# Reordered call lists of the four engines in a fused decoder layer (fewer changes of TensorE's tile shape)

### What does this kernel compute?

```python
x = _layernorm(x + attn(x))      # x: 32 x 256 x 256
x = _layernorm(x + xattn(x, ctx_1024, mask))
x = _layernorm(x + ffn(x))

# attn
q, k, v = x @ W_Q, x @ W_K, x @ W_V          # 16 heads, 8 groups
scores = where(causal_mask, -1000000.0, q k^T / sqrt(64))
out = einsum(softmax(scores) v, W_out) + b_out
# xattn
xn = layer_norm(x, ln_w, ln_b)
sim = (xn @ Wq * SCALE) k^T + where(valid, 0.0, -10000.0)
out = (softmax(sim) * valid) v @ Wout
# ffn
h = silu(x @ wg.T) * (x @ wu.T)
out = h @ wd.T
```

### What was edited?

The lists of calls of TensorE, ScalarE, VectorE and GpSimd are put in another order, and with them the tables `GEN_ITEMS`, `MASKED`, `EXPS`, `HIGHS` and `LOWS`, from which the semaphore counts come. No call is added, dropped or given other arguments. TensorE's list changes the shape of the array's tile 63 times, where it was 73. Of the four calls of `warm`, the one before `t4.fill("fFFN0")` now stands before `t5.fill("fFFN0")`, and the one after `t4.fill("fFFN2")` now stands behind the last product. At the end of VectorE's list the moments of the second half come ahead of the scaling of the first half's rows. The diff, cut to its core:

```diff
--- before.py
+++ after.py
@@ -40,56 +40,56 @@
...
-SPARE_FROM = 75
+SPARE_FROM = 73
...
-HIGHS = (0, 1, 2, 3, 4, 5, 6, 8, 7, 9, 11, 10, 13, 12, 14, 15, 16)
-LOWS = (0, 1, 2, 3, 4, 5, 6, 7, 8, 9, 13, 12, 14, 15, 16)
+HIGHS = (0, 1, 2, 3, 4, 5, 6, 9, 7, 8, 11, 10, 13, 12, 14, 15, 16)
+LOWS = (1, 2, 0, 3, 4, 5, 6, 7, 9, 8, 12, 13, 14, 15, 16)
 LOWS_BY_POOL = (11, 10)
...
@@ -919,221 +919,220 @@
             tm1.fill("nQ0")
             tm1.fill("nK0")
             t0.scores(0)
+            t0.fill("aQ1")
             t0.fill("aK1")
-            t0.fill("aQ1")
             t0.fill("aQ2")
             t0.scores(1)
             t0.transposed("a", 0)
+            t0.fill("aQ3")
             t0.fill("aXK")
+            t0.scores(2)
+            t0.transposed("a", 1)
             t0.fill("aV1")
-            t0.transposed("a", 1)
             t0.fill("aV0")
+            t0.scores(3)
+            t0.values("a", 0)
+            t0.values("a", 1)
+            t0.transposed("a", 2)
+            t0.fill("nK0")
+            t1.fill("aK1")
+            t0.transposed("a", 3)
+            t0.fill("nQ0")
+            t1.fill("aQ1")
             t1.fill("aXK")
-            t0.scores(2)
-            t0.fill("aQ3")
-            t0.values("a", 0)
-            t0.transposed("a", 2)
-            t0.scores(3)
-            t0.values("a", 1)
-            t0.transposed("a", 3)
+            t0.transposed("a", 4)
             t0.values("a", 2)
             t0.values("a", 3)
-            t0.fill("nK0")
-            t0.fill("nQ0")
-            t0.transposed("a", 4)
-            t1.fill("aQ1")
             t1.scores(0)
             t0.transposed("a", 5)
             t1.fill("aQ2")
+            t1.fill("aQ3")
+            t1.transposed("o", 6)
             t0.values("a", 4)
             t0.values("a", 5)
             t1.scores(1)
-            t1.transposed("o", 6)
-            t1.fill("aK1")
-            t1.fill("aQ3")
             t1.transposed("o", 7)
+            t1.fill("aV0")
             t1.fill("aV1")
+            t1.transposed("a", 0)
             t1.values("o", 6)
             t1.values("o", 7)
             t1.scores(2)
-            t1.transposed("a", 0)
-            t1.fill("aV0")
...
+                t4.fill("oXQ0")
                 t4.fill("oXQ1")
-                t4.fill("oXQ0")
+                t4.fill("oSIM00")
                 t4.fill("oSIM01")
-                t4.fill("oSIM00")
-                t3.warm(4, 10)
                 t4.fill("fT3")
                 t4.fill("oXV")
                 t4.fill("fFFN1", low)
-                t3.warm(4, 1)
                 t4.fill("fFFN0", low)
                 t4.fill("fFFN2", low)
-                t3.warm(4, 16)
+                t3.warm(4, 10)
                 t4.fill("oT201")
                 t4.fill("oT200")
                 t4.fill("fFFN3", low)
                 t4.fill("fFFN4", low)
+                t4.fill("oT210")
                 t4.fill("oT211")
-                t4.fill("oT210")
                 t4.fill("fFFN5", low)
...
@@ -1148,10 +1147,8 @@
                 t5.more("fDOWN1", 4, low)
                 t5.more("fDOWN1", 5, low)
                 t5.fill("fDOWN1", low)
+                t3.warm(4, 16)
                 t3.warm(4, 17)
-
-
-
 
             for bank, value in turns[1].read("oEXACT"):
                 pe.wait_ge(gen_read[bank], value)
...
@@ -1352,297 +1349,297 @@
             tm1.fill("nK0")
             split_high(3)
             split_high(4)
-            t0.exps(0, 1)
-            t0.fill("aK1")
             t0.exps(0, 0)
             t0.fill("aQ1")
             split_high(5)
+            t0.exps(0, 1)
+            t0.exps(1, 0)
+            t0.fill("aK1")
             t0.fill("aQ2")
-            t0.exps(1, 0)
-            t1.split_context()
+            split_high(6)
+            t0.probs_out("a", 0, 0)
             t0.exps(1, 1)
-            t0.probs_out("a", 0, 0)
             t0.probs_out("a", 0, 1)
-            t0.fill("aXK")
-            split_high(6)
-            t0.fill("aV1")
-            t0.exps(2, 0)
-            t0.exps(2, 1)
-            t0.fill("aV0")
-            split_high(8)
-            t0.exps(3, 0)
-            split_high(7)
-            t0.probs_out("a", 1, 1)
-            t0.probs_out("a", 1, 0)
             t0.fill("aQ3")
             t0.exps(3, 1)
+            t0.fill("aXK")
+            split_high(9)
+            t0.exps(2, 1)
+            t0.probs_out("a", 1, 1)
+            t0.exps(2, 0)
+            t0.probs_out("a", 1, 0)
+            t0.fill("aV1")
+            t0.fill("aV0")
+            t0.split_x()
+            t0.exps(4, 1)
+            t0.exps(3, 0)
+            t0.z_high_out("a", 0)
+            t0.exps(4, 0)
             t0.probs_out("a", 2, 1)
             t0.probs_out("a", 2, 0)
-            t1.fill("aXK")
-            t0.exps(4, 1)
-            t0.z_high_out("a", 0)
+            t0.exps(5, 1)
+            t0.fill("nK0")
+            t0.exps(5, 0)
...
@@ -1999,208 +1996,208 @@
                 .then_inc(xT_low.sem, 1)
             dve.wait_ge(pool_set.sem, SETS)
             tm1, t0, t1, t2, t3, t4, t5 = turns_with(turn)
-            split_low(0)
             split_low(1)
             split_low(2)
+            split_low(0)
+            split_low(3)
             t0.masked(0, 0)
+            split_low(4)
             t0.masked(0, 1)
-            split_low(3)
+            t0.masked(1, 1)
             t0.masked(1, 0)
-            split_low(4)
-            t0.masked(1, 1)
             t0.probabilities(0)
             split_low(5)
-            t0.masked(2, 0)
+            t0.masked(3, 0)
             t0.masked(3, 1)
             t0.masked(2, 1)
+            t0.masked(2, 0)
             t0.probabilities(1)
-            t0.masked(3, 0)
             split_low(6)
-            t0.probabilities(2)
-            t0.masked(4, 1)
             t0.masked(5, 0)
             t0.masked(4, 0)
             t0.masked(5, 1)
+            t0.masked(4, 1)
+            t0.probabilities(2)
             t0.probabilities(3)
+            t0.probabilities(4)
+            t0.masked(6, 0)
             t0.z_low_out("a", 0)
...
@@ -2257,8 +2254,8 @@
             t5.fill("fDOWN0")
             t5.moments_3(0)
             t5.fill("fDOWN1")
+            t5.moments_3(1)
             t5.y(0)
-            t5.moments_3(1)
             t5.y(1)
 
         @block.gpsimd
...
```

More of the change, by code:

```diff
@@ L958, in _ @@
             t1.scores(2)
-            t1.transposed("a", 0)
-            t1.fill("aV0")
             t1.transposed("a", 1)
+            t1.fill("oOUT0")
             t1.fill("oOUT1")
-            t1.fill("oOUT0")
-            t1.transposed("a", 2)
+            t1.scores(3)
             t1.values("a", 0)
             t1.values("a", 1)
-            t1.scores(3)
+            t1.transposed("a", 2)
+            t1.fill("nK0")
+            t1.fill("oXV")
             t1.transposed("a", 3)
-            t1.fill("oXV")
             t1.fill("nQ0")
-            t1.fill("nK0")
+            t1.fill("oT11")
+            t1.transposed("a", 4)
+            t1.fill("oT10")
             t1.values("a", 2)
             t1.values("a", 3)
-            t1.fill("oT10")
-            t1.fill("oT11")
             t2.scores(0)
-            t1.transposed("a", 4)
+            t1.transposed("a", 5)
             t2.fill("aQ1")
-            t1.transposed("a", 5)
             t1.fill("oXQ1")
@@ L993, in _ @@
             t2.transposed("a", 0)
+            t2.fill("aK1")
+            t2.fill("aV1")
             t2.fill("aV0")
-            t2.fill("aQ2")
-            t2.fill("aV1")
-            t2.transposed("a", 1)
+            t2.scores(2)
             t1.fill("oT200")
             t1.fill("oT201")
-            t2.scores(2)
+            t2.transposed("a", 1)
+            t1.fill("oT211")
             t1.fill("oT210")
-            t1.fill("oT211")
             t2.values("a", 0)
+            t1.fill("oXPV0")
             t2.values("a", 1)
-            t1.fill("oXPV0")
             t1.fill("oXPV1")
@@ L1020, in _ @@
-            t2.fill("oT10")
+            t1.fill("oEXACT")
+            t2.transposed("a", 4)
+            t2.fill("oXQ0")
             t3.scores(0)
[L1022 to L1027, removed]
-            def from_ffn_on(low):
-                t2.fill("oSIM00")
+            t2.fill("oSIM00")
+            def from_ffn_on(low):
+                t2.fill("fT3")
+                t2.transposed("a", 5)
+                t2.fill("oXQ1")
+                t3.fill("aQ1")
+                t2.fill("fFFN0", low)
+                t2.fill("fFFN1", low)
@@ L1031, in from_ffn_on @@
                 t3.transposed("o", 6)
-                t2.fill("fT3")
+                t3.scores(1)
                 t2.values("a", 4)
                 t2.values("a", 5)
-                t2.fill("fFFN0", low)
-                t2.fill("fFFN1", low)
-                t3.scores(1)
+                t2.fill("oSIM01")
                 t3.transposed("o", 7)
-                t2.fill("oSIM01")
-                t3.values("o", 6)
-                t2.fill("aXK")
```

(204 more changed lines are left out.)

351 lines of the change are left out of this document (152 added, 199 removed), and 74 rows, old and new, of tables (EXPS, GEN_ITEMS, MASKED).

### What does the profiler show before the change?

The page is one execution under the profiler, slowest core; times in us unless marked ns, Lnnn a source line. Parts: engine busy times, 40 slices in busy tenths (PEclk is TensorE's granted clock), DMA queues, the critical chain, the costliest instruction groups (busy, mean ns, idle before and its releaser), DMA issues.

```text
span 257.0 us, 6133 instructions; the slowest of 8 cores (255.6 to 257.0 us)
## 1 busy us (share of the span) xinstructions
PE 245.3 (95%) x2090; PEld 219.5 (85%) x2090; DVE 208.8 (81%) x745; ACT 185.4 (72%) x530; POOL 47.2 (18%) x72
## 2 busy tenths in 40 slices
PE   8999989999999999999999999999999999989990
PEld 8788778979789888899888898899899989979880
DVE  3397589687679899977989999877869978987882
ACT  3699999989999979975658886763687254265270
POOL 2000010126200000062000111411243211154240
PEclk9999999999999999999999999999999999999999
DMA  6998606400024200001000000010200010000011
GB/s 135 312 251 138 173 3 185 95 1 4 0 64 135 46 3 4 0 3 54 0 3 1 3 0 4 0 43 0 57 1 0 3 41 4 0 3 1 3 43 43
DMA packets 5648, 11.93 MB, mean 46 GB/s; under 512 B 752, under 2 KB 1904, under 8 KB 5616
## 3 DMA queue, kind: packets, MB, share of 16 engines
q1 hardware_dynamic: 5616, 11.51, 17.3%
HBM read 10.46 MB, written 1.05 MB: 45 GB/s over the span
## 4 chain that ended last, share of the span: by engine, by line
PE 74%; ACT 8%; DVE 8%; issue 3%; DMA 2%; POOL 2%; SPq 0%; POOLq 0%; DVEq 0%; ACTq 0%
PE gen L611 14%; PE gen L628 14%; PE s_ps L628 12%; PE s_ps L850 8%; PE z_ps L897 6%; PE pt_ps L874 3%; ACT SM L1275 3%; PE z_ps L899 2%; PE pt_ps L875 2%; PE pt_ps L879 2%; DMA QX<-in_wk 2%; PE gen L798 2%; PE gen L784 2%; PE gen L794 2%; ACT PT L1167 1%
## 5 line engine op out<-in xcount | busy, mean ns | idle before, releaser
L1275 ACT ACTIVATE SM<-SM,least 128x128 f32<-128x128 f32 (+1 forms) x128 | 56.7, 452 | 2.0 <-DVE least L1871 2.0
L1871 DVE CUSTOM_DVE_ANT_0 SM<-s_ps,causal 128x128 f32<-128x128 f32 (+1 forms) x128 | 38.1, 352 | 8.4 <-PE pt_ps L879 3.5
L1885 DVE TENSOR_SCALAR SM<-SM,total 128x256 f32<-128x256 f32 (+1 forms) x128 | 33.1, 322 | 1.1
L1167 ACT ACTIVATE PT<-pt_ps 128x512 f32<-128x512 f32 (+1 forms) x64 | 28.6, 486 | 1.5 <-PE pt_ps L875 1.2
L850 PE MATMUL s_ps<-KT,QT 64*128 64x256 f32 (+1 forms) x256 | 25.3, 337 | 0.0
L1275 ACT ACTIVATION_READ_ACCUMULATOR SM<-SM,least 128x1 f32 x128 | 25.2, 197 | 0.0
L2309 POOL TENSOR_TENSOR H_lo<-gated,H_hi 128x256 fp32r<-128x256 f32 x18 | 13.3, 746 | 51.9 <-ACT H_hi L1167 51.9
L897 PE MATMUL z_ps<-PT,Vt 128*64 128x256 f32 x128 | 21.0, 398 | 1.2 <-DVE Z_lo L1894 1.2
L850 PEld LDWEIGHTS s_ps<-KT,QT 64*128 64x128 f32 x256 | 18.1, 187 | 3.2 <-issue 1.8
L1167 ACT ACTIVATE Z_hi<-z_ps 128x512 fp32r<-128x512 f32 x16 | 9.5, 593 | 12.3 <-PE s_ps L628 5.4
L2365 POOL TENSOR_TENSOR xTs_lo<-xT_in,xTs_hi 128x512 fp32r<-128x512 f32 x3 | 3.9, 1290 | 74.0 <-ACT xTs_hi L1167 74.0
(11 more groups left out here) (302 smaller groups left out, 763.6 us busy)
## 6 DMA issues: line engine op xcount, KB each, us to landing
xT_in<-in_xT SPq DMA_DIRECT2D x4, 256.0 KB, 5.0
x_in<-in_x SPq DMA_DIRECT2D x4, 256.0 KB, 3.7
out<-rows SPq DMA_DIRECT2D x3, 256.0 KB, 2.1
SX<-in_wq SPq DMA_DIRECT2D x1, 512.0 KB, 8.0
rows<-in_wv SPq DMA_DIRECT2D x1, 512.0 KB, 9.1
xwk<-in_xwkv SPq DMA_DIRECT2D x1, 512.0 KB, 10.2
QX<-in_xwkv SPq DMA_DIRECT2D x1, 512.0 KB, 7.3
QP<-in_xwq SPq DMA_DIRECT2D x1, 512.0 KB, 5.3
```

The lines of the kernel that those rows point to most:

```text
L1167: return act.activation(o, i, ACT.Copy)
L1275: ins = act.activation(part, part, ACT.Exp, scale=-1.0, bias=least[:, i % 4, n:n + 1], accum_out=total[:, i % 4, n:n + 1])
L1871: ins = dve.tensor_tensor_reduce(SM[:, i % 4, at:at + keys], s_ps[bank][:, col:col + keys], causal[:, S - keys:S], -SCALE, -3 * NEG, ALU.a ...
L1885: ins = dve.tensor_scalar(part, part, total[:, i % 4, n:n + 1], None, ALU.mult)
```

### What were the times without the change?

| | us |
|---|---|
| time, median of 3 runs | 278.83 |
| time, lowest to highest | 258.73 to 279.67 |
| time of the profiled execution | 258.81 |
| span of the profiled execution, slowest core | 257.0 |
| spans of the eight cores | 255.6 to 257.0 |
| TensorE matmul busy | 245.3 (95%) |
| TensorE weight load busy | 219.5 (85%) |
| VectorE busy | 208.8 (81%) |
| ScalarE busy | 185.4 (72%) |
| GpSimd busy | 47.2 (18%) |

### Faster or slower?

Run time went up by 1.4%.

| | before | after |
|---|---|---|
| median time, us | 258.74 | 262.44 |
| span of the profiled execution, slowest core, us | 257.0 | 258.8 |
| spans of the eight cores, us | 255.6 to 257.0 | 256.8 to 258.8 |
| TensorE matmul busy, us | 245.3 | 244.5 |
| VectorE busy, us | 208.8 | 213.1 |

The changed kernel is slower: the ratio is 1.0141 (95% interval 1.0111 to 1.0171), which is 3.7 us. Its profiled execution took 260.60 us, the shortest measured, so the profile shows less than the usual loss.

A forecast was written before the change was run, and what follows sets the result against it. The prediction took TensorE to bound the kernel, busy 245.3 of 257.0 us. From the profiled 258.8 us it took 0.9 (tile changes), 0.4 (filler) and 0.3 (tail), with 0 for waits: 257.2 us, range 255.2 to 259.8.

The forecast's parts named there:

- TensorE bounds the kernel: From first scores to last projection TensorE is busy, 245.3 of 257.0 us; reordering only recovers order costs, few waits, and the tail.
- Ten fewer changes of tile: In TensorE's list, each change of tile costs about 0.09 us; ten fewer give 0.9 us, all on the path.
- A filler call moved behind the last product: One idle-filling call of about 0.44 us moves from the fourth turn to behind the last down projection, off the path: 0.4 us.
- The moments ahead of the scaling at the tail: At the end, the second half's moments no longer wait for the scaling of the first half's rows: about 0.3 us.
- Waits: as much as before: TensorE's waits of 1.2 and 1.1 us give way to about as much elsewhere: 0, some 2 us either way.
- The strongest way to the other side: In the first 80 us, reordered ScalarE or VectorE makes TensorE wait at three or four new places, a microsecond each: about 261 us.

### Why the prediction missed: the orders asked for data before it was there

**The main cause.** The new order moved the first products of the second batch element about 3.6 us ahead of where they had been (TensorE starts them at 31.1 us, before 34.7), but the DMA that brings their input is issued by another engine's list, which stayed as it was (22.4 us, before 23.2). ScalarE waits up to 2.2 us for the transfer, GpSimd makes the low half behind it in 1.3 us, and TensorE waits 0.6 to 1.6 us on seven of eight cores. It costs about half of the 3.7 us. Issuing this one load 3.2 us earlier (median of the cores) gave the changed kernel 1.9 us back on the slowest core and 1.4 us on the median one (1.41% slower became 0.88%), the old order up to 85 us gave 1.8 us back, and the same earlier load in the kernel before was worth about 0.25 us on the median core. The cores also lie further apart with this wait: the slowest is 2.0 us behind the median one in the changed kernel, 1.5 with the load issued earlier, and 0.8 with the old order up to 85 us. With only the first 85 us in the new order, a core on which ScalarE started on the load at 27.1 us had a span of 253.9 us and one where it started at 30.7 us a span of 259.5.

**The other half** of the loss, 1.9 us, lies behind 85 us and stands with the old order of the first 85 us as well (0.80% slower). Part of it comes from VectorE. Between 183 and 214 us, over the eight cores, TensorE had 89% of the chain that ended last and VectorE 9%; in the new order VectorE has 81% and TensorE 2%. Outside this stretch the change is smaller (from 85 to 183 us TensorE has 91% before and 86% after). The chain of waits of core 0 from 183 to 214 us, before and then after (start, us, what):

```profile
185.87 2.08 PE s_ps L628 x16
187.95 2.72 PE gen L628 x24
...
201.67 2.26 PE s_ps L628 x18
203.93 2.04 PE gen L628 x18
```

```profile
186.26 2.68 DVE SM L1882 x4
...
199.02 0.79 DVE SX L1748
...
209.51 0.44 DVE x_in L1784
...
212.59 0.73 DVE rows L1701 x2
```

VectorE, though busy for only 82% of the span, had no reserve at these places. Moving three pairs of scalings (3.4 us of VectorE's work) ahead of the gates in that stretch made the kernel 3.9 us slower, so VectorE's order does set the time there. It cannot be the whole of the other half: with only the part behind 221 us in the new order TensorE keeps 91% of the chain between 183 and 214 us, and that kernel is 1.7 us slower than the kernel before. Which single move of the late half costs most stays open: with three suspected places put back the kernel was 0.7 us slower on the median core, and the stretch from 85 to 221 us alone costs 2.0 us, the part behind 221 us alone 1.7, and the two together 1.9.

**Point by point.**

- *TensorE bounds the kernel, so order can only take back or add small things.* It did before, with 73 to 77% of the chain on the eight cores. The step forgot that the order itself decides which engine bounds at a place: after the change TensorE has 44 to 63% of the chain and VectorE 19 to 28%.
- *Ten fewer changes of tile at 0.09 us each give 0.9 us.* The price was right (0.205 us between starts with a change of tile, 0.113 without), and the gain was real. The boundaries between calls, at their shortest distance, came down from 34.4 to 33.0 us, which is 1.4 us, more than forecast; behind a call on 64-row tiles a boundary takes 0.306 us, which the one price left out. "TensorEngine Tiling (Array Packing)" of the Trainium skill, section "Key Properties", states that a change of tiling mode drains TensorE; the 0.09 us agree with it. The gain is there in the slower kernel, but the waits are larger.
- *A filler call moved behind the last product gives 0.4 us.* It gave nothing, by the traces of both kernels. Before, three filler calls stood ahead of the fourth turn's transposes, after only one, but these transposes wait for GpSimd either way, 1.1 us before and 1.5 us after. From the cross-attention's query projection to these transposes it takes 12.2 us in both kernels.
- *The moments ahead of the scaling at the tail give 0.3 us.* They gave nothing that the traces show: from the end of the products to the end of the span it is 6.67 us before and 6.68 after. Both scalings still have to follow, and the second one ends it.
- *Waits: as much as before, so 0, give or take 2 us.* This is the term that failed, and with it the range, which ended at 259.8 us where 262.4 was measured. In the profiled execution waiting grew by 3.6 us at the median core (20.9 to 24.5), and the metric took another 1.2 us from the cores drifting apart, since the transfer's landing differs from core to core (ScalarE starts on it over 2.6 us of spread, where it had been 0.6). The forecast had no term for the spread. "As much as before" had no row behind it; no item of the new order was compared with the time at which its data would be there.
- *The strongest way to the other side: ScalarE or VectorE out of order in the first 80 us, three or four new waits of a microsecond, 261 us.* The direction and the size were close to what came. Only half of it lies in the first 85 us, and there ScalarE was not late but early, and waited for a DMA. The case was named, and yet the range ended below its 261 us.

What the profile before could have told: its row of the DMA issues gives the landing of these loads.

```profile
xT_in<-in_xT SPq DMA_DIRECT2D x4, 256.0 KB, 5.0
```

The load was issued at 23.2 us, so by this median of four loads it was there at about 28.2 us, and its first reader came at 32.5 us. The slack was 4.3 us, and the new order moved this reader on ScalarE up by 5.0 us, to 27.5 us (29.11 less its wait of 1.59). The median flatters: this one of the four loads took 4.0 to 6.1 us on the eight cores before, and 4.9 to 6.8 after.

### What carries over to other kernels?

When lists of several engines are put in another order, look first for what the new order asks for earlier, and for each such item compare its new time with the landing of its transfer; the DMA issues have to move with it. Fewer changes of TensorE's tile are worth their 0.09 us each only if TensorE still sets the pace: before trading an order for them, check how full the other engines are at the places where their results are due sooner. On a metric of the slowest of eight cores, a wait that ends on a DMA costs more than its median, here 1.9 us on the slowest core and 1.4 us on the median one, for waits of 0.6 to 1.6 us on TensorE.

### What did the runs show of the hardware that was not expected?

- A scaling of 128x128 or 128x256 float32 elements on VectorE, 316 ns at the mean when alone, took up to 2456 ns when GpSimd was in an elementwise instruction on 154 to 1024 elements per partition. In the new order 19 of 128 met a GpSimd instruction and seven of them were drawn out, and VectorE's scalings took 37.7 us instead of 33.1.
- The landing of the same 256 KB load differed by 2 us between the cores of one execution (4.0 to 6.1 us from its issue before, 4.9 to 6.8 after). Where nobody waits for it, the slowest core is 0.7 us behind the median one; with the new order of the first 85 us alone it is 2.0 us behind.
- Leaving 64-row tiles took longer than the other changes of tile: 0.306 us from the last product of such a call to the next call, against 0.205 us.
- Losses from the order of work do not add up over stretches: 2.0 us and 1.7 us alone, 1.9 us together.
